# Token rows kept in two tables instead of one: normalised rows and residual rows, six scatters a batch

## The diff under test

The table is cut in two: `token_rows_n` with the 256 normalised values and `token_rows_res` with the residual values and the token's number. `rowbuf` becomes `nbuf` and `hbuf`. Each batch sends six scatters, the three of `nbuf` first; the last three count on a semaphore of their own, `rows_h_sent`. The first `xs` load and SyncE's wait ahead of the low half still wait on `rows_sent`, which now counts the normalised scatters alone. ScalarE's `rows_h`, VectorE's `place_rows` and the first `hs` load wait on `rows_h_sent`. There are 30 writes of padding rows in place of 15.

```diff
-        rows = nc.dram_tensor("token_rows", [ROWS, ROW], F32)
+        rows_n = nc.dram_tensor("token_rows_n", [ROWS, D], F32).ap()
+        rows_res = nc.dram_tensor("token_rows_res", [ROWS, ROW_H], F32).ap()
...
                     for t in range(NT):
-                        pool.indirect_dma_start(rows, bass.IndirectOffsetOnAxis(pos[:, t:t + 1], 0),
-                                                rowbuf[:, t, :], None).then_inc(rows_sent, 16)
+                        pool.indirect_dma_start(rows_n, bass.IndirectOffsetOnAxis(pos[:, t:t + 1], 0),
+                                                nbuf[:, t, :], None).then_inc(rows_sent, 16)
+                    for t in range(NT):
+                        pool.indirect_dma_start(rows_res, bass.IndirectOffsetOnAxis(pos[:, t:t + 1], 0),
+                                                hbuf[:, t, :], None).then_inc(rows_h_sent, 16)
...
                 if not (isinstance(bb, int) and bb == 0):
-                    ac.wait_ge(rows_sent, bb * (NT * 16))
-                copy(rowbuf[:, :, D:2 * D], h1[:, bass.ds((bb % H_RING) * (NT * D), NT * D)]
+                    ac.wait_ge(rows_h_sent, bb * (NT * 16))
+                copy(hbuf[:, :, 0:D], h1[:, bass.ds((bb % H_RING) * (NT * D), NT * D)]
...
-                ac.dma_start(xs[:, par, :], rows[bass.ds(row, SLOT), 0:D]).then_inc(xs_landed[par], 16)
+                ac.dma_start(xs[:, par, :], rows_n[bass.ds(row, SLOT), :]).then_inc(xs_landed[par], 16)
...
-                ac.dma_start(hs[:, par, :], rows[bass.ds(row, SLOT), D:2 * D + 4]).then_inc(hs_landed[par], 16)
+                ac.dma_start(hs[:, par, :], rows_res[bass.ds(row, SLOT), :]).then_inc(hs_landed[par], 16)
...
+                    if isinstance(s, int) and s == 0:
+                        ac.wait_ge(rows_h_sent, B * NT * 16)
                     load_hs(s, par)
...
             def place_rows(bb):
...
+                if not (isinstance(bb, int) and bb == 0):
+                    ve.wait_ge(rows_h_sent, bb * (NT * 16))
```

More of the change, by code:

```diff
@@ L44 @@
 ROWS = E * STRIDE + SPARE * SLOT
-ROW = 516
+ROW_H = D + 4
 NO_TOKEN = 2 * T
@@ L87, in tower @@
     with ctx:
-        rows = nc.dram_tensor("token_rows", [ROWS, ROW], F32)
-        rows = rows.ap()
+        rows_n = nc.dram_tensor("token_rows_n", [ROWS, D], F32).ap()
+        rows_res = nc.dram_tensor("token_rows_res", [ROWS, ROW_H], F32).ap()
         halves = [nc.dram_tensor(f"expert_w_{n}", [E, 128, WCOLS], F32).ap() for n in ("hi", "lo")]
@@ L159, in tower @@
         halfs = sb("halfs", [128, NT])
-        rowbuf = sb("rowbuf", [TP, NT, ROW])
+        nbuf = sb("nbuf", [TP, NT, D])
+        hbuf = sb("hbuf", [TP, NT, ROW_H])
         cnt = sb("cnt", [128, E])
@@ L206, in tower @@
         pad_start = cursor[0]
-        pad = sb("pad", [128, ROW])
+        pad = sb("pad", [128, ROW_H])
         raw = sb("raw", [128, N_SPLIT, CHUNK])
@@ L277, in tower @@
         aggr_made = [sem(f"aggr_made{i}") for i in range(3)]
-        rows_sent, pads_sent = sem("rows_sent"), sem("pads_sent")
+        rows_sent, rows_h_sent, pads_sent = sem("rows_sent"), sem("rows_h_sent"), sem("pads_sent")
         table_step, table_made = sem("table_step"), sem("table_made")
@@ L466, in _ @@
             sp.wait_ge(rows_sent, B * NT * 16)
+            sp.wait_ge(rows_h_sent, B * NT * 16)
             load_halves(2, (0, 1))
@@ L546, in emit @@
                 if -1 in rels:
-                    pool.wait_ge(pads_sent, (E + SPARE) * 16)
+                    pool.wait_ge(pads_sent, 2 * (E + SPARE) * 16)
                     pool.wait_ge(h_copied, nth(b - 1, 1, 0))
@@ L559, in emit @@
                     for r in [e * STRIDE for e in range(E)] + [E * STRIDE + n * SLOT for n in range(SPARE)]:
-                        pool.dma_start(rows[r:r + SLOT, :], pad[:, :]).then_inc(pads_sent, 16)
+                        pool.dma_start(rows_n[r:r + SLOT, :], pad[:, 0:D]).then_inc(pads_sent, 16)
+                        pool.dma_start(rows_res[r:r + SLOT, :], pad[:, :]).then_inc(pads_sent, 16)
             phase_one(pool, emit)
@@ L740, in _ @@
             ve.wait_ge(dve_const, 2)
-            V.memset(pad[:, 2 * D:2 * D + 1].bitcast(I32), NO_TOKEN).then_inc(dve_const, 1)
+            V.memset(pad[:, D:D + 1].bitcast(I32), NO_TOKEN).then_inc(dve_const, 1)
             V.memset(nT_hi[:, :, L:LP].bitcast(F32), 0.0)
             V.memset(nT_lo[:, :, L:LP].bitcast(F32), 0.0)
-            V.memset(rowbuf[:, :, 2 * D:], 0.0)
+            V.memset(hbuf[:, :, D:], 0.0)
             ve.wait_ge(pool_const, 7)
@@ L863, in place_rows @@
                 ve.wait_ge(rank_taken, nth(bb, 1, 0))
+                if not (isinstance(bb, int) and bb == 0):
+                    ve.wait_ge(rows_h_sent, bb * (NT * 16))
                 V.tensor_copy(cnt[:, :], cnt_new[:, :]).then_inc(cnt_made, 1)
                 V.tensor_tensor(r2[:, :, :], r1[:, :, :], onehot[:, :, :], ALU.mult).then_inc(place_step, 1)
-                V.tensor_copy(rowbuf[:, :, 2 * D].bitcast(I32), token_of[0:TP, :]).then_inc(place_step, 1)
+                V.tensor_copy(hbuf[:, :, D].bitcast(I32), token_of[0:TP, :]).then_inc(place_step, 1)
                 ve.wait_ge(place_step, nth(bb, 3, 1))
@@ L926, in emit @@
                             ve.wait_ge(rows_sent, (b - 1) * (NT * 16))
-                        normalise(rowbuf, lambda t: h1[:, bass.ds(((b - 1) % H_RING) * (NT * D) + t * D, D)], 2)\
+                        normalise(nbuf, lambda t: h1[:, bass.ds(((b - 1) % H_RING) * (NT * D) + t * D, D)], 2)\
                             .then_inc(normed_out, 1)
@@ L1235, in unit @@
                         pe.wait_ge(normed_out, nth(bb, 1, 0))
-                    src = n1 if kind == "nT" else rowbuf
+                    src = n1 if kind == "nT" else nbuf
                     for c in range(2):
```

## The program it belongs to

```python
h = _L0_tok_ref(x, conv_w, conv_b, ln_gamma, ln_beta)      # 8 x 375 x 256
h = h + _L0_attn_ref(_layernorm(h), W_qkv, W_out)          # 16 heads of 64, causal
h = h + _L0_ffn_ref(_layernorm(h), router_w, router_b, w1, b1, w2, b2)

# _L0_ffn_ref, x being the normalised rows
top1 = argmax(softmax(x @ router_w + router_b))
for i in range(8):
    a, g = split(x @ w1[i] + b1[i])                        # 256 -> 2 x 1024
    y = (a * sigmoid(g)) @ w2[i] + b2[i]                   # 1024 -> 256
    out = out + where(top1 == i, y, 0)
```

## The kernel as it stood

| | |
|---|---|
| median of 3 runs | 989.66 us |
| the profiled execution | 990.09 us, its span 988.4 us |
| TensorE (PE) busy | 933.3 us, 94% of the span |
| VectorE, ScalarE, GpSimd busy | 698.0, 507.1, 225.4 us |
| mean granted clock of TensorE | 0.981 |
| chain that ended last | PE 77%, ACT 10%, DMA 6%, issue 3%, DVE 2% |

### Profiler output for the unedited kernel

How to read it: one execution, slowest core, us unless ns; L and a number is a source line. 1 busy time by engine, 2 the same in 40 slices (tenths; PEclk the granted TensorE clock), 3 DMA queues, 4 the chain that set the end, 5 groups by cost and what they waited for, 6 DMA issues and landing times.

```text
span 988.4 us, 23388 instructions
## 1 busy us (share of the span) xinstructions
PE 933.3 (94%) x6278; PEld 776.8 (79%) x6279; DVE 698.0 (71%) x2386; ACT 507.1 (51%) x1457; POOL 225.4 (23%) x214
## 2 busy tenths in 40 slices
PE   7899999999999999999999999954999999999996
PEld 5777878787877887887877877843888888888885
DVE  4677687778688778778868867755666666666664
ACT  3566667667657657567657667521323222222221
POOL 3435133233132224223222223220010101011011
PEclk8999999999999999999999999986999999999999
DMA  8057556145336344434435335566858577881110
GB/s 286 23 191 242 154 161 203 54 161 189 96 128 194 121 131 153 146 121 154 159 96 189 130 96 191 195 234 213 317 214 333 193 301 279 314 327 48 31 35 6
DMA packets 73785, 168.31 MB, mean 170 GB/s; under 512 B 11435, under 2 KB 33714, under 8 KB 70648
## 3 DMA queue, kind: packets, MB, share of 16 engines
q1 hardware_dynamic: 56448, 146.15, 42.3%
q0 software_dynamic: 8064, 13.26, 4.5%
q10 hardware_dynamic: 9208, 8.21, 2.9%
HBM read 104.00 MB, written 64.55 MB: 171 GB/s over the span
## 4 chain that ended last, share of the span: by engine, by line
PE 77%; ACT 10%; DMA 6%; issue 3%; DVE 2%; POOL 0%; ACTq 0%; SPq 0%; POOLq 0%; DVEq 0%
PE aux L1151 41%; PE sA L1151 10%; PE pv L1302 9%; ACT probs L633 5%; PE sB L1151 4%; PE tA L1151 3%; DMA ew<-expert_w_hi 2%; DMA ew<-expert_w_lo 2%; PE sA L1289 2%; PE tA L1289 2%; ACT probsT L581 2%; PE tB L1289 1%; PE sB L1289 1%; PE tB L1383 1%; PE tA L1383 1%
## 5 line engine op out<-in xcount | busy, mean ns | idle before, releaser
L633 ACT ACTIVATE probs<-probs,nmax 125x125 f32<-125x125 f32 (+2 forms) x384 | 188.3, 495 | 12.8 <-DVE nmax L885 12.8
L518 POOL TENSOR_TENSOR raw<-raw,raw_hi 128x512 fp32r<-128x512 f32 x96 | 121.6, 1288 | 250.1 <-DVE nmax L885 243.4
L691 ACT ACTIVATE sg<-gs 128x512 f32<-128x512 f32 x62 | 39.2, 632 | 199.8 <-DVE gs L1106 199.8
L896 DVE TENSOR_SCALAR probs<-probs,rinv 125x125 f32<-125x125 f32 (+2 forms) x384 | 111.4, 347 | 4.5
L581 ACT ACTIVATE aT_hi<-pv 128x375 fp32r<-128x375 f32 x64 | 31.0, 485 | 160.2 <-PE pv L1302 160.2
L1151 PE MATMUL aux<-nT_hi,wq_hi 128*128 128x376 f32 x256 | 96.7, 378 | 1.6 <-DVE nT_lo L784 1.6
L1302 PE MATMUL pv<-probsT,vv 125*64 125x375 f32 (+2 forms) x768 | 95.4, 382 | 1.2 <-ACT probsT L581 1.2
L1151 PE MATMUL aux<-ew,actT_hi 128*128 x496 | 95.7, 291 | 0.9 <-DVE yo L1126 0.9
L568 POOL DMA_INDIRECT out_rows<-yo,ids x31 | 30.2, 974 | 283.5 <-DVE yo L1126 274.7
L1302 PEld LDWEIGHTS pv<-probsT,vv 125*64 125x64 f32 x768 | 49.8, 136 | 52.2 <-issue 41.3
L1151 PE MATMUL aux<-nT_hi,wq_lo 128*128 128x376 f32 x256 | 85.5, 334 | 0.0
(11 more groups left out here) (215 smaller groups left out, 2476.2 us busy)
## 6 DMA issues: line engine op xcount, KB each, us to landing
raw<-in_w SPq DMA_DIRECT2D x96, 256.0 KB, 3.8
expert_w_hi<-raw_hi SPq DMA_DIRECT2D x96, 256.0 KB, 2.5
expert_w_lo<-raw SPq DMA_DIRECT2D x96, 256.0 KB, 3.0
ew<-expert_w_hi SPq DMA_DIRECT2D x8, 3072.0 KB, 12.2
ew<-expert_w_lo SPq DMA_DIRECT2D x8, 3072.0 KB, 10.7
ew<-in_b SPq DMA_DIRECT2D x8, 1024.0 KB, 5.0
xT_in<-in_xT SPq DMA_DIRECT2D x8, 750.0 KB, 5.0
hs<-token_rows ACTq DMA_DIRECT2D x31, 130.0 KB, 2.1
```

The costliest lines, as they stand in the source:

```text
L518: pool.tensor_tensor(raw[:, i, :].bitcast(F32R), raw[:, i, :], raw_hi[:, i, :].bitcast(F32), ALU.subtract).then_inc(chunk_lo_made, 1)
L633: last = nc.scalar.activation(s, s, ACT.Exp, bias=nmax[:, h % 4, t:t + 1], scale=-1.0, accum_out=rsum[:, h % 4, t:t + 1])
L691: nc.scalar.activation(sg[:, j, :], gs[:, j, :], ACT.Sigmoid).then_inc(gated, 1)
L896: last = V.tensor_scalar(s, s, rinv[:, h % 4, t:t + 1], None, ALU.mult)
```

## Timing with the edit

Change in run time: +0.71%.

The changed kernel took 997.41 us, the median of 4 runs (996.53 to 999.46), against 990.54 us for 4 runs of the kernel before: 1.0071 times the time before, with a 95% interval of 1.0050 to 1.0092. It is slower by about 7 us.

The account below looks back on a forecast made before the run. PE bounds most of the span, but the seam waits on last routing, scatters, first rows, then second expert's weights; 4 us delay, less 0.8 gain, plus 0.7 contention, about 4 us slower: 993.5 us, range 990.0 to 997.5.

Parts of the forecast that it names:

- Where it acts, and which way: Before the last routing: residual copy waits for the sixth scatter, n2T copies behind it; last routing slips 2.5 to 5.5 us.
- What the load beside it costs: At the sixth scatter's landing: the first expert's low-half weights, running beside it, add 1 to 3 us.
- the landing at 659.5: Sixth scatter of the batch before the last: begins about 652.7, lands about 659.5 if nothing is in its way.
- the earliest start given for the n2T copies: In ScalarE's program behind the 0.84 us residual copy: n2T copies begin at about 660.5 to 663.5, against 657.89 before.
- What half the bytes bring: At the first rows' wait for three half-size scatters: 6.31 us landing mostly latency, so a gain of 0.5 to 1 us.
- The first rows and the weights behind them: After the last scatters: first rows' load and next weights share queues with residual scatters, 0.5 to 1 us more.
- The sum: Whole kernel: 4 us of delay, less 0.8 of gain, plus 0.7 of contention, about 4 us slower.
- The other side: At the seam: half-size scatters land far sooner, copy stays off the path, first rows 2 us earlier, 988 us; faster 0.08.

## Afterwards

### Why the prediction was right in its direction and too small in its size

The main cause of the loss: when the rows were split, the scatters of normalised values alone came to release the load of the first expert's low half, 2.9 us earlier than before (652.32 against 655.23), while the residual scatters were still to come. That load (3 MB, with 1.1 MB of biases behind it) and the scatters shared the DMA engines, and the last residual scatter landed 13.8 us after it began. ScalarE's residual copy waits for it and stands ahead of the n2T copies, which feed the last batch's router, so the routing and the last scatters slipped by 9.8 us; 6.4 of them were left at the end of the span. Two runs show it from both sides. With the load held back until all six scatters have landed, the changed kernel takes 987.97 us in place of 997.41. With the load merely released early in the kernel before, that one goes from 990.86 to 997.89 us, in a single run.

**Where it acts, and which way: right.** The prediction said that the residual copy would wait for the sixth scatter, that the n2T copies stand behind it, and that the last routing would slip. The trace has TensorE's router idle for the n2T copies:

```profile
PE aux L1161 <- ACT n2T L587: 9.3, 1, 9.3
```

With the copy moved behind the n2T copies, and the load left early, the kernel took 990.09 us, at a ratio of 0.9994 (0.9976 to 1.0013) to the kernel before.

**What the load beside it costs: the term that failed.** The prediction let the sixth scatter land at about 659.5 and added "1 to 3 us" for the weights beside it. It landed at 666.9. Held apart from the load, the same scatter lands 4.0 us after it begins; beside it, 13.8. The load costs 9.8 us, and not 1 to 3. A second slip hid part of the first: the landing at 659.5 rested on the 7.1 us of a scatter of whole rows, and without the load the scatter would have landed at about 657.1 (653.08 and 4.0). In the working, 652.7 and 7.1 give 659.8 and not 659.5, and the earliest start given for the n2T copies, 660.5, has the copy's 0.84 us in it but nothing for the load. The row to look for is what each queue moved. In the changed kernel, from 655 to 660 us, the scatters' queue moved 0.08 MB in 70 packets and the weights' queue 2.04 MB in 83. In the run with the load held back the scatters' queue moved this, from 650 to 655 us, with the engines to itself:

```profile
q0 software_dynamic: 410, 0.44, 32.7%
```

Beside the load the two queues got through nearly the same number of packets, but a packet of weights has some 25 KB (2.04 MB by 83) and one of the scatters 1.1 KB on average, with 51 of the 70 under 512 bytes. That would come about if each small packet stood behind a large one; the views do not show single packets in their order. The Trainium skill, "DMA: Bandwidth & Descriptors", section "Queues, rings and completion order", says that a DMA engine goes round the queues that have work packet by packet. The near-equal counts, 70 and 83, agree with it; in the kernel before with the load released early the same 5 us have 33 and 88, which turns alone do not account for. So it is shown that the load delays the scatter, and by how much; that turns by packet are the reason is not shown.

**What half the bytes bring: sized too low.** The prediction took the 6.31 us of a scatter's landing for latency in the main and gave 0.5 to 1 us of gain. A scatter of half the bytes landed in 3.9 us in the changed kernel and in 3.81 with the load held back, so the gain is 2.4 to 2.5 us: over a third of the 6.31 went with the bytes. Over all 24 scatters of normalised rows the profile gives a median of 3.8 us to landing, where whole rows had 5.7. The same page of the Trainium skill, section "Anatomy of one DMA — SWDGE (gpsimd) path", gives a GpSimd DMA about 2.0 us and 1 us for every 436 KB, by which halving 258 KB would save an estimated 0.3 us; these runs show eight times that, and the measurement decides.

**The first rows and the weights behind them: about right.** 0.5 to 1 us was foreseen. The first rows' load took 2.98 us in place of 2.08, and the next high half 10.08 in place of 10.51.

**The sum.** Forecast: 4 of delay, less 0.8, plus 0.7. Measured up to the start of the next weights: 9.8 of delay (0.4 of it already there before the seam), less 2.4, plus 0.9, is 8.3 against the trace's 8.2. At VectorE's last `yo`, its last result, 7.4 are left (988.69 against 981.27), and at the end of the span 6.4. That last 1.0 goes with the two tables: from the last `yo` to the end it is 7.1 us in the kernel before and 7.0 in the same kernel with the load released early, and 6.1 in the changed kernel and in both runs made from it. None of the traces shows why. The predicted 993.5 us was about 4 us short of the 997.41 measured. That this lies within the range to 997.5 is in part luck: against a load that cost 7 to 9 us more than foreseen stood a scatter that lands sooner by itself, a larger gain behind it, and 1.0 us at the end that was not in the sum.

**The other side.** The way to a faster kernel was said to be scatters that land far sooner, with 988 us. The halves do land far sooner when nothing crosses them, and with the load held back the kernel does take 987.97 us. But the first rows then landed 0.8 us earlier (677.52 against 678.30) and not 2, and about 1 us more came from the last stretch, so that number was met in part by another way. The split itself was sound; what it released by the way cost the time.

### What to carry to other kernels

When a wait is relaxed, list everything else that counts on the same semaphore: here a wait of SyncE, which had kept a 3 MB load out of the way of small scatters, was loosened together with the one that was meant. A transfer of many small packets beside a bulk load is to be sized by the time that the bulk load takes, not by its own bytes (here 13.8 us in place of 4.0); if somebody on the critical path waits for it, let the bulk load wait. And where an engine's program has a copy that waits for a DMA, put the copies that the next stage needs ahead of it.

### What the runs showed of the hardware that was not expected

Scatters of 125 rows from GpSimd landed in 3.8 to 4.0 us with rows of about 1 KB, and in 6.3 to 7.1 us with rows of about 2 KB (7.08 us in the run of the kernel before with the early load, where no load was under way then). The time falls with the bytes, by less than half for half of them (medians 3.8 and 5.7), though the engines were on average far from full: three scatters of half rows had 32.7% of the engines' time with nothing beside them. The traces do not show which part of a scatter takes that time.

Beside a weights load, 13.8 to 14.9 us were measured for both sizes (13.8 with half rows, 14.9 with whole ones). Counted from the issue of the load it is 14.6 us with half rows (666.91 less 652.32) and 13.3 with whole ones (662.99 less 649.71): the landing followed the load more than the scatter's own size.
